# The attention output opens the convolution's bank by one-pass transposes, in a fused attention and mixture-of-experts kernel

### What is the reference?

```python
x = x + attn(layernorm(x)); x = x + moe(layernorm(x))

def attn(h):                      # q, k with rotary embedding
    kv, ksum, vsum = einsum('bshd,bshe->bhde', k, v), k.sum(1), v.sum(1)
    att = (q @ kv * scale + vsum) / (q @ ksum * scale + seq_len)
    o = att + depthwise_conv_5_taps(v) + bias
    return (o * (h @ Wg.T)) @ Wo.T

def moe(y):                       # top 2 of 8 by softmax(y @ gate_w.T)
    return sum(comb_w[..., e] * (silu(y @ w1[e] + b1[e]) @ w2[e] + b2[e]) for e in range(8))
```

### Which lines change?

The attention output of batch c now goes first into the bank, in step c+1, as real transposes (`is_transpose`, one pass) of which the first opens the bank; the convolution of the same batch follows at the end of that step and adds onto it. VectorE gates the bank at the head of the next step. For the last batch the convolution comes first, in step 16 behind the numerator, and the attention output is added as before. The tokens' halves xnT_h and xnT_l get three buffers in place of two, since they are read a step longer.

```diff
+N_XN = 3
-        xnT_h = [... for i in range(2)]
-        xnT_l = [... for i in range(2)]
+        xnT_h = [... for i in range(N_XN)]
+        xnT_l = [... for i in range(N_XN)]
...
+            def convolve(c, fresh):
+                if c == 0:
+                    pe.wait_ge(s["second_in"], 16)
+                    pe.wait_ge(s["wsplit"], 5)
+                    pe.wait_ge(s["bef_set"], 1)
+                after(pe, "o_ready", c)
+                x_h, x_l = xnT_h[c % N_XN], xnT_l[c % N_XN]
+                for t in range(TAPS):
+                    product(CV[:], wconv_h[:, t, :], wconv_l[:, t, :], x_h[:, t:t + S], x_l[:, t:t + S],
+                            fresh and t == 0, t == TAPS - 1, "conv_psum" if t == TAPS - 1 else None, onto=not fresh)
...
+                if c == NB - 1:
+                    convolve(c, True)        
...
                 if on(i, 1):
                     after(pe, "att_ready", c + 1)
+                    after(pe, "o_ready", c)
                     for j in range(SUB):
-                        last = nc.tensor.matmul(CV[:, j * P:(j + 1) * P], att[:, j, :], idn, start=False, stop=True,
-                                                skip_group_check=True)
+                        at = CV[:, j * P:(j + 1) * P]
+                        if c < NB - 1:
+                            last = nc.tensor.matmul(at, att[:, j, :], idn, start=(j == 0), stop=(j == SUB - 1), is_transpose=True,
+                                                    skip_group_check=True)
+                        else:
+                            last = nc.tensor.matmul(at, att[:, j, :], idn, start=False, stop=True, skip_group_check=True)
                     last.then_inc(s["a_tr"], 1)
...
-                if on(i, 0):
-                    after(pe, "o_ready", b)
-                    ...
-                    for t in range(TAPS):
-                        product(CV[:], wconv_h[:, t, :], wconv_l[:, t, :], xnT_h[par][:, t:t + S], xnT_l[par][:, t:t + S],
-                                t == 0, t == TAPS - 1, "conv_psum" if t == TAPS - 1 else None)
+                if on(i, 1) and c < NB - 1:
+                    convolve(c, False)
...
 # ScalarE (xnT_h) and VectorE (xnT_l), step i
-                    after(..., "conv_psum", i)
+                    after(..., "conv_psum", i - 1)
...
 # VectorE
+            def gated(b):
+                after(dve, "a_tr", b + 1)
+                after(dve, "conv_psum", b + 1)
+                after(dve, "wo_psum", b)
+                nc.vector.scalar_tensor_tensor(oT[:], CV[:], lb, gT[b % 2][:], ALU.add, ALU.mult).then_inc(s["o_ready"], 1)
...
             def step(i, par):
+                if on(i, 2) and d < NB - 1:
+                    gated(d)
                 if on(i, 1):
...
                     shift_logits(i - 3)
-                if on(i, 1):
-                    after(dve, "a_tr", c + 1)
-                    after(dve, "wo_psum", c)
-                    nc.vector.scalar_tensor_tensor(oT[:], CV[:], lb, gT[o][:], ALU.add, ALU.mult).then_inc(s["o_ready"], 1)
+                if c == NB - 1:
+                    gated(c)
                 if on(i, 3):
                     choose(i, par)
```

More of the change, by code:

```diff
@@ L190, in build @@
         xn = sa("xn", [P, SUB, D])
-        xnT_h = [sa(f"xnT_h{i}", [P, S + 2 * PAD], F32R) for i in range(2)]
-        xnT_l = [sa(f"xnT_l{i}", [P, S + 2 * PAD], F32R) for i in range(2)]
+        xnT_h = [sa(f"xnT_h{i}", [P, S + 2 * PAD], F32R) for i in range(N_XN)]
+        xnT_l = [sa(f"xnT_l{i}", [P, S + 2 * PAD], F32R) for i in range(N_XN)]
         tabk = sa("tabk", [P, 2, SUB, D])
@@ L424, in transposes, with product @@
                 last.then_inc(s[name], 1)
[L426 to L430, removed]
+            def product(dst, w_h, w_l, r_h, r_l, first, last, done=None, onto=False):
+                nc.tensor.matmul(dst, w_h, r_h, start=first, stop=False, skip_group_check=onto)
+                nc.tensor.matmul(dst, w_l, r_h, start=False, stop=False, skip_group_check=onto)
+                third = nc.tensor.matmul(dst, w_h, r_l, start=False, stop=last, skip_group_check=onto)
                 if done:
@@ L433, in product, with project @@
                 return third
-            def project(dst, n, par, name):
-                product(dst, wproj_h[:, n, :], wproj_l[:, n, :], xnT_h[par][:, PAD:PAD + S], xnT_l[par][:, PAD:PAD + S],
+            def project(dst, n, b, name):
+                product(dst, wproj_h[:, n, :], wproj_l[:, n, :], xnT_h[b % N_XN][:, PAD:PAD + S], xnT_l[b % N_XN][:, PAD:PAD + S],
                         True, True).then_inc(s[name], 1)
+            def convolve(c, fresh):
[8 more added lines that the diff above has]
+                            fresh and t == 0, t == TAPS - 1, "conv_psum" if t == TAPS - 1 else None, onto=not fresh)
             pe.wait_ge(s["first_in"], 16)
@@ L459, in step @@
                         pe.wait_ge(s["wsplit"], 2)
-                    project(qp[:, 0:512], 0, par, "q_psum")
-                    project(qp[:, 512:1024], 1, par, "qp_psum")
+                    project(qp[:, 0:512], 0, b, "q_psum")
+                    project(qp[:, 512:1024], 1, b, "qp_psum")
                 if on(i, 4):
@@ L509, in step @@
                         dst = kvp[:, 2 * j * D:2 * (j + 1) * D]
-                        nc.tensor.matmul(dst, xnT_h[par][:, rows], wproj_h[:, 3:5, :], start=True, stop=False)
-                        nc.tensor.matmul(dst, xnT_h[par][:, rows], wproj_l[:, 3:5, :], start=False, stop=False)
-                        last = nc.tensor.matmul(dst, xnT_l[par][:, rows], wproj_h[:, 3:5, :], start=False, stop=True)
+                        nc.tensor.matmul(dst, xnT_h[b % N_XN][:, rows], wproj_h[:, 3:5, :], start=True, stop=False)
+                        nc.tensor.matmul(dst, xnT_h[b % N_XN][:, rows], wproj_l[:, 3:5, :], start=False, stop=False)
+                        last = nc.tensor.matmul(dst, xnT_l[b % N_XN][:, rows], wproj_h[:, 3:5, :], start=False, stop=True)
                     last.then_inc(s["kvp_psum"], 1)
@@ L535, in step @@
                         after(pe, "x2_ready", i - 1)
-                    project(GW[:], 2, par, "g_psum")
-                if on(i, 0):
-                    after(pe, "o_ready", b)
[L540 to L543, removed]
-                    for t in range(TAPS):
-                        product(CV[:], wconv_h[:, t, :], wconv_l[:, t, :], xnT_h[par][:, t:t + S], xnT_l[par][:, t:t + S],
-                                t == 0, t == TAPS - 1, "conv_psum" if t == TAPS - 1 else None)
+                    project(GW[:], 2, b, "g_psum")
+                if on(i, 1) and c < NB - 1:
+                    convolve(c, False)
             for i in range(-LEAD, NB + LAG):
@@ L663, in step @@
                     after(act, "xnT_psum", i + 2)
-                    after(act, "conv_psum", i)
+                    after(act, "conv_psum", i - 1)
                     after(act, "vs_psum", i)
-                    nc.scalar.activation(xnT_h[o][:, PAD:PAD + S], XB[:], ACT.Copy, accum_out=xsum[o][:]).then_inc(s["xnTh_ready"], 1)
+                    nc.scalar.activation(xnT_h[(i + 1) % N_XN][:, PAD:PAD + S], XB[:], ACT.Copy, accum_out=xsum[o][:]).then_inc(s["xnTh_ready"], 1)
                 if on(i, 0):
@@ L792, in _ @@
         def _(dve):
-            for i in range(2):
+            for i in range(N_XN):
                 nc.vector.memset(xnT_h[i][:].bitcast(F32), 0.0)
@@ L840, in low_tokens @@
                     after(dve, "xnTh_ready", i + 2)
-                    after(dve, "conv_psum", i)
-                    nc.vector.tensor_tensor(xnT_l[o][:, PAD:PAD + S], XB[:], xnT_h[o][:, PAD:PAD + S].bitcast(F32),
+                    after(dve, "conv_psum", i - 1)
+                    at = (i + 1) % N_XN
+                    nc.vector.tensor_tensor(xnT_l[at][:, PAD:PAD + S], XB[:], xnT_h[at][:, PAD:PAD + S].bitcast(F32),
                                             ALU.subtract).then_inc(s["xnTl_ready"], 1)
@@ L1007, in step @@
                     shift_logits(i - 3)
-                if on(i, 1):
-                    after(dve, "a_tr", c + 1)
-                    after(dve, "wo_psum", c)
-                    nc.vector.scalar_tensor_tensor(oT[:], CV[:], lb, gT[o][:], ALU.add,
-                                                   ALU.mult).then_inc(s["o_ready"], 1)
+                if c == NB - 1:
+                    gated(c)
                 if on(i, 3):
```

### What does the profiler show before the change?

How to read it: one execution, slowest core, us unless ns; L and a number is a source line. 1 busy time by engine, 2 the same in 40 slices (tenths; PEclk the granted TensorE clock), 3 DMA queues, 4 the chain that set the end, 5 groups by cost and what they waited for, 6 DMA issues and landing times.

```text
span 585.0 us, 10652 instructions
## 1 busy us (share of the span) xinstructions
PE 508.0 (87%) x2913; PEld 416.2 (71%) x2913; DVE 468.7 (80%) x1414; ACT 297.4 (51%) x658; POOL 364.8 (62%) x318
## 2 busy tenths in 40 slices
PE   2999899999999999984207999999999999999990
PEld 1787688877887778763205887887887887878870
DVE  6678979999999999876534878787888888989882
ACT  2434424443444433221203776776777777777771
POOL 3333267777777777777750000188888888888774
PEclk9999989999999999985556999999999999999995
DMA  8524986885888831111176566788999999999854
GB/s 304 152 73 145 341 304 240 291 291 203 290 290 292 291 120 35 39 45 43 53 268 241 199 239 242 265 272 269 283 302 328 290 296 310 315 300 298 308 171 142
DMA packets 65035, 134.23 MB, mean 229 GB/s; under 512 B 8144, under 2 KB 24656, under 8 KB 59856
## 3 DMA queue, kind: packets, MB, share of 16 engines
q1 hardware_dynamic: 51408, 116.23, 55.8%
q0 software_dynamic: 13568, 17.32, 12.7%
HBM read 29.83 MB, written 62.54 MB: 158 GB/s over the span
## 4 chain that ended last, share of the span: by engine, by line
PE 38%; POOL 21%; DVE 14%; issue 12%; DMA 8%; ACT 3%; SPq 2%; POOLq 1%; DVEq 0%; ACTq 0%
POOL rows_in L733 11%; DMA wst<-wres 6%; POOL rs L755 3%; PE qp L428 3%; PE rows L423 3%; PE qp L430 3%; PE qp L429 3%; DVE tmp L910 3%; PE kvp L428 3%; PE kvp L430 3%; PE kvp L429 3%; POOL got L772 3%; POOL ktok L748 2%; PE conv L428 2%; POOL first_got L777 2%
## 5 line engine op out<-in xcount | busy, mean ns | idle before, releaser
L733 POOL DMA_INDIRECT rows_in<-yrow,slots x128 | 124.5, 973 | 49.2 <-issue 31.2
L772 POOL DMA_INDIRECT got<-rows_out,slots x64 | 65.8, 1028 | 94.8 <-issue 93.6
L1108 DVE TENSOR_TENSOR hl<-hf,hh 128x512 fp32r<-128x512 f32 x156 | 109.0, 699 | 5.4
L703 ACT ACTIVATE hf<-qp,wst 128x512 f32<-128x512 f32 x104 | 72.2, 694 | 41.4 <-PE qp L430 36.8
L1106 DVE CAST hh<-hf 128x512 fp32r<-128x512 f32 x156 | 70.8, 454 | 27.0 <-ACT hf L703 25.2
L781 POOL DMA_INDIRECT xres<-rows_out,slots x48 | 80.9, 1685 | 14.6 <-issue 14.0
L628 ACT ACTIVATE yrow<-xres,nb,rs 128x128 f32<-128x128 f32 x64 | 26.4, 482 | 57.4 <-DVE nb L941 57.4
L755 POOL TENSOR_TENSOR rs<-ve,half 128x8 f32<-128x8 f32 x20 | 35.9, 1793 | 19.7 <-DVE ve L836 19.4
L703 ACT ACTIVATE hf<-kvp,wst 128x512 f32<-128x512 f32 x52 | 36.1, 694 | 21.5 <-PE kvp L430 20.0
L428 PE MATMUL qp<-xT_h,wst 128*128 128x512 f32 x104 | 45.5, 437 | 1.6 <-DVE xT_l L1067 1.6
L689 ACT ACTIVATE yo<-gate_wo,wv 128x128 f32<-128x128 f32 x156 | 44.4, 373 | 0.8 <-PE gate_wo L423 0.7
(11 more groups left out here) (191 smaller groups left out, 1451.5 us busy)
## 6 DMA issues: line engine op xcount, KB each, us to landing
wst<-wres SPq DMA_DIRECT2D x39, 1030.5 KB, 5.2
rows_out<-tail SPq DMA_DIRECT2D x28, 1280.0 KB
xg<-rows_in SPq DMA_DIRECT2D x39, 272.0 KB, 3.5
rows_out<-yo SPq DMA_DIRECT2D x39, 256.0 KB, 2.8
wraw<-in_w_experts SPq DMA_DIRECT2D x8, 512.0 KB, 4.4
out_x<-xres SPq DMA_DIRECT2D x16, 256.0 KB
rows_in<-tail SPq DMA_DIRECT2D x9, 272.0 KB, 2.1
rows_in<-yrow,slots POOLq DMA_INDIRECT x128, 4.6
```

Of the source, the lines that this page charges most:

```text
L703: nc.scalar.activation(hf[c][:], hbank(t, c), ACT.Silu, bias=b_part(wst[t % NBUF], c, 1)).then_inc(s["h_silu"], 1)
L733: nc.gpsimd.indirect_dma_start(rows_in, bass.IndirectOffsetOnAxis(ap=slots[:, f, k, j:j + 1], axis=0), rows_of(f)[:, j, :], None).then_inc ...
L772: nc.gpsimd.indirect_dma_start(got[b % N_GOT][:, j, :], None, rows_out, bass.IndirectOffsetOnAxis(ap=slots[:, b, 1, j:j + 1], axis=0)).the ...
L1108: nc.vector.tensor_tensor(hl[c][:], hf[c][:], hh[c][:].bitcast(F32), ALU.subtract).then_inc(s["h_low"], 1)
```

### How fast was the old version?

| quantity | value |
|---|---|
| median of three runs | 586.04 us |
| profiled execution, its own time | 586.76 us |
| its span | 585.0 us |
| TensorE busy over the span | 508.0 us, 87% |
| VectorE busy | 468.7 us, 80% |
| GpSimd busy | 364.8 us, 62% |
| 140 to 180 us (attention, all five batches in flight): TensorE, VectorE, GpSimd busy of 40 us | 38.64, 37.27, 31.97 us |
| granted TensorE clock there, and from 260 to 280 us | 1.00, 0.50 |

### Did it help?

The kernel now needs 1.0% more time.

| quantity | before | after |
|---|---|---|
| median of 14 executions each | 585.27 us | 595.97 us |
| lowest and highest | 582.57 to 587.59 us | 587.38 to 608.97 us |
| ratio of the times | | 1.0105, 95% interval 1.0067 to 1.0144 |
| profiled execution, its own time and span | 586.76, 585.0 us | 604.57, 602.8 us |
| mean granted TensorE clock over that span | 0.932 | 0.906 |

The ratio leaves out executions more than 1.5% above the fastest of their kernel, and the profiled one of the changed kernel is of these; none of its shorter ones was profiled. Here the spread is itself a result of the change: the medians of all executions differ by 1.8%, and the time of the changed kernel goes with its clock. Its two fastest executions have a span of 585.6 and 585.7 us at a mean clock of 0.938; its seven with spans above 600 us have 0.906 to 0.912.

A forecast was written before the change was run, and what follows sets the result against it. The prediction took the chain of waits round GpSimd, with VectorE's slot arithmetic between, to close the attention loop, not TensorE. 586.0 less 3.5 (first steps) plus 1.5 (drain), steady state 0, gave 584.0 us, range 579.0 to 589.0.

The forecast's parts named there:

- All of it turns into more waiting for q_s; steady state: 0.: Attention steps with scatters: the 0.54 us a batch saved on TensorE becomes waiting for q_s, changing the time by 0.
- The gating at the head of a step costs nothing.: Attention steps: VectorE's 0.75 us gating, moved before kvbd, delays nb by about 0.26 us, which tmp (1.69 us) should swallow.
- The transposes save 0.54 us a batch.: Attention transposes on TensorE: 1.14 us a batch falls to 0.60 us, 8 us over fifteen batches.
- The first steps give 3.5 us.: Steps before the scatters: 3.4 us of convolution waits and 2.7 us of transpose work go; half reaches the end, -3.5 us.
- The drain costs 1.5 us.: Kernel's drain: the last convolution, about 3.6 us, moves behind the numerator and delays the last batch by perhaps 1.5 us.
- The way to the other side: Attention loop: 0.26 us slip not swallowed, VectorE becomes the loop, 3 us; drain 2 us; 590 us; chance of slower 0.22.

### Why was the prediction wrong?

The forecast was 584.0 us, between 579.0 and 589.0 us; the median came out at 595.97 us.

**The main cause: the time saved on TensorE became pauses, and behind the pauses its clock was halved.** In the profiled execution of the changed kernel the mean granted clock from 100 to 220 us was 0.90 (1.00 before). In eight steps it went to its low level of 1.2 GHz for some 3.4 us, and those steps took about 17.2 us in place of 15.3 us, 15.6 us in all, where the two spans differ by 17.8 us.

The runs bear it out from both sides. With the one-pass transposes kept and merely issued twice, so that TensorE was as long at them as before, the clock from 100 to 220 us was 1.00 and the step 15.3 us. With plain matmuls in place of the transposes it was the same. With plain matmuls and 0.47 us of other work a batch left out, the clock was 0.91 and the steps 17.2 us. With 0.70 us a batch left out of the unchanged kernel it was 0.94, and the kernel took 591.2 us against 583.4 us.

How much of the loss is this? The medians differ by 10.7 us (595.97 against 585.27). With the transposes doubled the loss was 4.6 us, with plain matmuls 3.5 us, so 6 to 7 us go with the falls, and the rest stays with the new order. By the ratios, which leave out the longest executions, the changed kernel (1.0105, 1.0067 to 1.0144) isn't told apart from the one with doubled transposes (1.0088, 1.0056 to 1.012): what the falls cost in the shorter executions is not shown.

What orders the kernels is how long TensorE's visible pauses are in a step at around 100 to 200 us. Where they came to 0.7 to 0.9 us (the kernel before; plain matmuls; doubled transposes; transposes in the old order; two thrown-away matmuls in front of wo, the output projection, in the changed kernel), the clock stayed at 1.00 in every step there. Where they came to 1.2 us (the changed kernel; plain matmuls with less convolution) or 1.4 us (the kernel before with less convolution), it fell, but not in every step. In the changed kernel the step with pauses of 0.36 and 0.83 us at 226 us kept its clock, and in the kernel before with less convolution two of the first four pauses of 1.4 us were followed by a fall, and two were not. The first of the eight falls came behind pauses of 0.17 and 0.83 us. So the sum of a step's pauses tells the kernels apart, not the steps; what else decides is open. Part of it feeds itself. In a slow step VectorE waits 1.38 us for the projections and is held 1.2 us longer at lg, then GpSimd waits 1.70 us for VectorE, and the next pauses are long again; one fast step of the changed kernel, at 243 us, had a single pause of 0.80 us. Nor is it known why some executions, at a mean clock of 0.938 and spans of 585.6 us, escape most of the falls.

The falls came back without any transpose in that place, and doubled transposes kept the clock up, so the transpose mode did not cause them. The Trainium skill, page "TensorE: Matmul & The Clock Gate", section "Part 4: PE-mode transpose", says that a transpose doesn't count as activity of TensorE as a matmul does; no run here bears that out as the cause.

**"All of it turns into more waiting for q_s; steady state: 0."** This is the step of the prediction that failed. It said that the 0.54 us saved a step would become waiting for q_s (q times the sine table of the rotary embedding, made by VectorE) and cost nothing. The waiting came (0.69 us before; 0.39 us for the gated output oT and 0.83 us for q_s after), and at full clock the loop did stand still, at about 15.3 us a step. What the prediction put at nothing was the price of waiting: behind the longer pauses the clock halved, 1.8 us for each slow step and 15.6 us in the profiled execution. The profile before held the hint. From 260 to 280 us, where TensorE was busy for 9.74 of 20 us, its clock was 0.50, and from 60 to 85 us, with 22.11 of 25 us, it was 0.86.

**The gating at the head of a step costs nothing.** The prediction let nb (a step of the layer norm) slip behind rs by 0.26 us, and the slot product tmp make up for it. At full clock, in the new order with plain matmuls, nb didn't wait for rs, tmp took 1.64 us where it took 1.70 us, and GpSimd's wait for the slots stayed at 1.3 us, with the step at 15.34 us. That it costs the loop nothing was right. In the slow steps it isn't free of effect: wo waits 0.39 us for the gating.

**The transposes save 0.54 us a batch.** Measured 1.14 less 0.63, 0.51 us. Right.

**The first steps give 3.5 us.** Too large. The prediction added 3.4 us of waits to 2.7 us of work saved and took half, which is 3.0 us and not 3.5. And the 3.4 us were waits of the convolution's weight loads; its matmuls had waited 1.6 us. These waits went as foreseen, but wo waited 2.7 us once, and the numerator's waits for q_s grew from 2.7 us in all (1.7 us the longest) to 4.2 us (3.1 us). The gain was 1.3 us at the fourth step and 0.4 us at the fifth. With the same one-pass transposes in the old order it was 2.6 us at the fifth, so the new order gave it away.

**The drain costs 1.5 us.** Behind the loop the last convolution stands on its own, and the prediction priced that right only for a drain at a high clock: 1.4 us to the last oT with plain matmuls, 1.5 us with doubled transposes. Where the last convolution met the low clock it was 4.9 us in the profiled execution and 6.7 us with two thrown-away matmuls in front of wo. That last kernel, its loop restored, took 591.4 us against 583.4 us. This is the second cause. The profiled execution with doubled transposes was also 2.7 us late at step 16, from its first steps, and how the rest is shared with the experts' stage, whose length differs by some microseconds between the traces, stays open.

**The way to the other side.** It named VectorE as the new loop, at 590 us. Slower was right, the reason was not: VectorE did come into the loop, but only in the slow steps, behind the halved clock.

### What carries over to other kernels?

Before taking work off TensorE, ask what closes the loop. If it is another engine, the saving becomes a pause on TensorE, and if the pauses of a step grow beyond what the trace shows at full clock, the clock can fall and the matmuls behind them take longer (0.21 us each in place of 0.12 us here): 0.5 us saved a step turned into 1.8 us lost in each slow one. Read the granted clock of every stage, and compare several executions: a spread that widens from 5 to 22 us while the fastest time moves by 5 is a sign of it. And when a rotation moves work behind the loop's last step, price it at the clock of the drain.

### What did the hardware show that was not expected?

A small VectorE subtraction of 128x32 elements (lg) took 0.19 us in the kernel before and 1.40 us in the changed one, mean over 120 to 220 us. In the changed kernel it starts at 166.42 us and ends at 167.84 us, as GpSimd's ktok (166.48 to 167.78 us) ends. In the kernel before it was pr, 0.91 us, that ran beside ktok, so a shift of the phase moves the cost from one small operation to another. The Trainium skill, page "GPSIMD Engine Reference", section "1. Specifications", says that the two engines share their interfaces to SBUF, and names contention with VectorE instructions that have two inputs there; lg, pr and tmp are of that kind, and the durations agree.

The low stretches of the clock came with the step: in the changed kernel one in each of eight steps of about 17.2 us, always over the same matmuls, so that the same work paid for it each time.
